# Experts' tiles moved into attention's program, between the last batch's rows and norms

## The edit

`experts` is gone as a program. A class `Experts` issues the same work from inside `attend`, on memory that `attend` has stopped using: weights in Q and K (four buffers, each filled by four DMAs of 512 KB), rows in V, hidden values in PT, sums in Z and R, PSUM in the banks of the scores and of the values. SyncE starts the weights of tiles 0 to 3 and the first rows while the last batch still runs. The list `tail` is cut in two: up to the last unit's turns it runs as before, with the turn of tile 0's rows put in ahead of the last unit's chain on the engines; the rest is dealt out behind the tiles, in numbers given by SIZES. ScalarE's table is changed for each of the two inverse roots.

```diff
+class Experts:
+    ROWS, NGROUP, NW, HALVES, NF = 4, -(-NTILE // 4), 4, 2, FF // P
+    HOME = (6144, 7168), (2048, 5120), (3072, 4096), (0, 1024)
...
+        self.w1 = lent["Q"][:].rearrange("p h t -> p (h t)").bitcast(F32)
+        self.w2 = lent["K"][:].rearrange("p h t -> p (h t)").bitcast(F32)
+        self.rows = [lent["V"][:, k].rearrange("p n h w -> p (n h w)").rearrange("p (n c) -> p n c", c=C) for k in range(2)]
+        self.xT = lent["early"][:].rearrange("p (k c t) -> p k c t", k=2, c=CK)
+        self.hT = [lent["PT"][:, k, 0:2, :].rearrange("p h q -> p (h q)").rearrange("p (f t) -> p f t", t=P) for k in range(2)]
+        self.yrow = [lent["PT"][:, k, 2, 0:C] for k in range(2)]
+        self.x, self.acc = (lent["Z"][:, k, 0:NT * C].rearrange("p (n c) -> p n c", c=C) for k in range(2))
+        self.back = [lent["R"][:, k, 0:NT * C].rearrange("p (n c) -> p n c", c=C) for k in range(2)]
...
+        self.hid = [lent["sB"][0][:, 0, :], lent["sB"][0][:, 1, :], lent["sB"][1][:, 0, :]]
+        self.yp = lent["sB"][1][:, 1, :]
+        self.xb = lent["oB"]
...
+    def load(self, sp, t):
+        i = t % self.NW
+        if t >= self.NW:
+            sp.wait_ge(self.mixed, t - self.NW + 1)
+        e = sp.value_load(self.route["own"][0:1, t:t + 1], min_val=0, max_val=NE - 1)
+        for k in range(2):
+            for m, w in enumerate((self.w1, self.w2)):
+                sp.dma_start(w[:, self.HOME[i][k]:self.HOME[i][k] + FF],
+                             self.io["w12"][bass.ds(e, 1), :, (2 * m + k) * FF:(2 * m + k + 1) * FF]
+                             .rearrange("o p f -> (o p) f")).then_inc(self.w_here[i], 16)
+    def load_rows(self, sp, k):
+        t0, t1 = self.ROWS * k, min(self.ROWS * (k + 1), NTILE)
+        if k >= 2:
+            sp.wait_ge(self.turned, self.ROWS * (k - 1))
+        sp.dma_start(self.rows[k % 2][:, 0:t1 - t0, :],
+                     self.route["xs"][t0 * P:t1 * P, :].rearrange("(n p) c -> p n c", p=P)) \
+            .then_inc(self.rows_here[k % 2], 16)
...
+    def store(self, sp, t):
+        sp.wait_ge(self.copied, t + 1)
+        sp.dma_start(self.route["ys"][t * P:(t + 1) * P, :], self.yrow[t % 2]).then_inc(self.y_sent[t % 2], 16)
...
+    def turn_rows(self, pe, t):
+        k = t // self.ROWS
+        pe.wait_ge(self.rows_here[k % 2], 16 * (k // 2 + 1))
+        if t:
+            pe.wait_ge(self.xt_ready, t)
+        for c in range(CK):
+            m = pe.transpose(self.xb[:, c * P:(c + 1) * P], self.rows[k % 2][:, t % self.ROWS, c * P:(c + 1) * P], self.ident[:])
+        m.then_inc(self.turned, 1)
+    def first(self, pe, t, q):
+        y, i = 2 * t + q, t % self.NW
+        if q == 0:
+            pe.wait_ge(self.xt_ready, t + 1)
+            pe.wait_ge(self.w_here[i], 64 * (t // self.NW + 1))
+        if y >= 3:
+            pe.wait_ge(self.gelu, y - 2)
+        for k in range(4):
+            f = 4 * q + k
+            for c in range(CK):
+                m = pe.matmul(self.hid[y % 3][:, k * P:(k + 1) * P],
+                              self.w1[:, self.HOME[i][c] + f * P:self.HOME[i][c] + (f + 1) * P],
+                              self.xT[:, t % 2, c, :], start=(c == 0), stop=(c == CK - 1))
+        m.then_inc(self.hidden, 1)
+    def second(self, pe, t):
+        i = t % self.NW
+        pe.wait_ge(self.gelu, 2 * t + 2)
+        if t:
+            pe.wait_ge(self.copied, t)
+        for f in range(self.NF):
+            at = self.HOME[i][f // 4] + f % 4 * C
+            m = pe.matmul(self.yp[:, 0:C], self.hT[t % 2][:, f, :], self.w2[:, at:at + C],
+                          start=(f == 0), stop=(f == self.NF - 1))
+        m.then_inc(self.mixed, 1)
+    def gelus(self, act, t, q):
+        if t >= 2:
+            act.wait_ge(self.mixed, t - 1)
+        act.wait_ge(self.hidden, 2 * t + q + 1)
+        act.activation(self.hT[t % 2][:, 4 * q:4 * q + 4, :].rearrange("p f t -> p (f t)"), self.hid[(2 * t + q) % 3],
+                       ACT.Gelu).then_inc(self.gelu, 1)
...
+    def copy_xt(self, dve, t):
+        dve.wait_ge(self.turned, t + 1)
+        if t >= 2:
+            dve.wait_ge(self.hidden, 2 * (t - 2) + 2)
+        dve.tensor_copy(self.xT[:, t % 2].rearrange("p c t -> p (c t)"), self.xb[:, 0:C]).then_inc(self.xt_ready, 1)
+    def copy_y(self, dve, t):
+        dve.wait_ge(self.mixed, t + 1)
+        if t >= 2:
+            dve.wait_ge(self.y_sent[t % 2], 16 * (t // 2))
+        dve.tensor_copy(self.yrow[t % 2], self.yp[:, 0:C]).then_inc(self.copied, 1)
...
+        CHAINED = ("log_sum", "log_distance", "inverse", "row_bias", "hyp_exp")
+        cut = tail.index(("turn", NU - 1, 0, 0))
+        finish = [item for item in tail[:cut] if item[0] not in CHAINED] + [("x_turn", 0), ("x_copy", 0)]
+        finish += [item for item in tail[:cut] if item[0] in CHAINED]
+        SIZES, waiting = (3, 2, 2, 2, 1) + (3,) * (NT - 1) + (2, 2, 2, 2, 0, 2, 2, 2, 2), tail[cut:]
+        for t in range(NTILE + 1):
+            if t < NTILE:
+                finish += [("first", t, 0), ("gelu", t, 0), ("first", t, 1), ("gelu", t, 1)]
+            if t + 1 < NTILE:
+                finish += [("x_turn", t + 1), ("x_copy", t + 1)]
+            if t:
+                finish += [("second", t - 1), ("y_copy", t - 1)]
+            take = SIZES[t] if t < len(SIZES) else 0
+            finish, waiting = finish + waiting[:take], waiting[take:]
+            if t == len(SIZES):
+                finish += [("expert_bias",)]
+        assert not waiting
...
+            sp.wait_ge(valued.sem, valued.at(B - 1, 11))
+            ex.load(sp, 0)
+            sp.wait_ge(valued.sem, valued.at(B - 1, 23))
+            ex.load(sp, 1)
+            sp.wait_ge(spread_out, 16 * NCOL)
+            ex.load_rows(sp, 0)
+            ex.load_rows(sp, 1)
+            sp.wait_ge(wide_full.sem, wide_full.at(B - 1, wide[last_argument]))
+            ex.load(sp, 2)
+            sp.wait_ge(valued.sem, valued.at(B - 1, NQ - 1))
+            ex.load(sp, 3)
+            sp.wait_ge(d_inv.sem, d_inv.at(B - 1, NU - 1))
+            sp.wait_ge(mid_sent.sem, mid_sent.at(0))
+            ex.load_mixed(sp)
+            for t in range(NTILE):
+                if t + ex.NW < NTILE:
+                    ex.load(sp, t + ex.NW)
+                if t % ex.ROWS == 2 and t // ex.ROWS + 2 < ex.NGROUP:
+                    ex.load_rows(sp, t // ex.ROWS + 2)
+                ex.store(sp, t)
+            ex.store_out(sp)
...
-            for item in tail:
-                do(B, B - 1, item, tail_wide)
+            for item in finish:
+                if item[0] == "x_turn":
+                    if item[1] == 0:
+                        pe.wait_ge(o_copied.sem, o_copied.at(B - 1, 5))
+                    ex.turn_rows(pe, item[1])
+                elif item[0] == "first":
+                    if item[1:] == (0, 0):
+                        pe.wait_ge(prob.sem, prob.at(B - 1, 2 * NQ - 1))
+                    ex.first(pe, *item[1:])
+                elif item[0] == "second":
+                    ex.second(pe, item[1])
+                else:
+                    do(B, B - 1, item, tail_wide)
-            for item in tail:
-                do(B - 1, item)
+            for item in finish:
+                if item[0] == "gelu":
+                    if item[1:] == (0, 0):
+                        act.wait_ge(valued.sem, valued.at(B - 1, NQ - 1))
+                        act.preload_act_table_set("gelu_and_others")
+                    ex.gelus(act, *item[1:])
+                elif item[0] == "inverse_root":
+                    act.preload_act_table_set("natural_log_exp_and_others")
+                    do(B - 1, item)
+                    act.preload_act_table_set("gelu_and_others")
+                else:
+                    do(B - 1, item)
+            act.preload_act_table_set("natural_log_exp_and_others")
+            ex.roots(act)
...
-            for item in tail:
+            for item in finish:
                 do(B, B - 1, item)
+            ex.gather(pool)
...
-            for item in tail:
-                do(B, B - 1, item, tail_wide)
-def experts(nc, io, x_mid, route):
...
-        NW = 6
-        ROWS = ((0, 2), (2, 8), (8, NTILE))
...
+            for item in finish:
+                if item[0] == "x_copy":
+                    if item[1] == 0:
+                        dve.wait_ge(o_moved.sem, o_moved.at(B - 1))
+                    ex.copy_xt(dve, item[1])
+                elif item[0] == "y_copy":
+                    ex.copy_y(dve, item[1])
+                elif item[0] == "expert_bias":
+                    ex.add_bias(dve)
+                else:
+                    do(B, B - 1, item, tail_wide)
+            for a in range(ex.HALVES):
+                ex.mix(dve, a)
+                ex.normalize(dve, a)
...
-        experts(nc, io, x_mid, route)
```

(168 more changed lines are left out.)

## The computation

```python
def _L0_attn_ref(x, ...):          # 6 dot heads, 4 hyperbolic heads, 6 cosine heads, causal
    ...
    return y @ proj_w.T + proj_b

def _L0_ffn_ref(x, scores, expert_weights, expert_indices, w1, w2, bias):
    xf = x.reshape(-1, hs)
    flat_idx = expert_indices.reshape(-1)
    order = jnp.argsort(flat_idx)
    tok = order // top_k
    xs = xf[tok]
    h = gelu(ragged_dot(xs, w1, tokens_per_expert))
    ys = ragged_dot(h, w2, tokens_per_expert)
    ys = ys * flat_w[order][:, None]
    out = zeros_like(xf).at[tok].add(ys)
    return out.reshape(sl, bs, hs) + bias

x = layernorm(x + _L0_attn_ref(x, ...))
x = layernorm(x + _L0_ffn_ref(x, ...))    # the kernel runs the experts for the 1024 tokens of batch 0
```

## Baseline

| | us |
|---|---|
| median of 3 runs | 2009.93 (2007.54 to 2014.39) |
| the profiled execution's own time | 2006.02 |
| its span | 2004.4 |
| TensorE busy | 1614.2 (81%) |
| ScalarE busy | 1387.3 (69%) |
| VectorE busy | 1196.0 (60%) |
| GpSimd busy | 754.7 (38%) |
| DMA queue q1, share of 16 engines | 35.4% |

### Its profile

One profiled execution on the slowest core, in us unless ns is written; L12 is line 12 of the kernel. 1 busy time (PEld: TensorE's weight loads), 2 busy tenths in 40 slices (PEclk: granted clock), 3 DMA queues, 4 the chain that ended last, 5 costly groups with the idle time before them and its releaser, 6 DMA issues. The chain is left out here.

```text
span 2004.4 us, 38754 instructions
## 1 busy us (share of the span) xinstructions
PE 1614.2 (81%) x13082; PEld 910.1 (45%) x13082; DVE 1196.0 (60%) x3014; ACT 1387.3 (69%) x1456; POOL 754.7 (38%) x369
## 2 busy tenths in 40 slices
PE   8999847877977997798689779977977896628993
PEld 4665513433433443444344334433443443418993
DVE  5877746535865775576568657665865775521013
ACT  3665648986887888788788978987897888401110
POOL 3334434343443543443343335334343655300003
PEclk9999969978998998999899889988998998859997
DMA  4699741452055005504420650254055101149862
GB/s 169 198 245 291 217 126 33 99 88 47 2 86 138 14 13 95 119 12 73 98 67 2 107 119 12 34 95 108 2 86 132 44 21 43 43 184 412 314 232 74
DMA packets 66080, 215.18 MB, mean 107 GB/s; under 512 B 16945, under 2 KB 26801, under 8 KB 57105
## 3 DMA queue, kind: packets, MB, share of 16 engines
q1 hardware_dynamic: 56704, 179.35, 35.4%
q0 software_dynamic: 9200, 33.43, 5.6%
HBM read 144.14 MB, written 68.58 MB: 106 GB/s over the span
## 5 line engine op out<-in xcount | busy, mean ns | idle before, releaser
L1152 ACT ACTIVATE a_PT<-a_s 128x1024 f32<-128x1024 f32 (+3 forms) x576 | 459.8, 810 | 151.4 <-PE a_s L971 86.4
L1230 POOL TENSOR_TENSOR a_Z<-a_Z,a_R 128x2182 f32<-128x2182 f32 x64 | 290.1, 4534 | 451.8 <-ACT a_R L1164 445.0
L968 PE MATMUL a_s<-Q,K 96*128 96x512 bf16 (+7 forms) x1152 | 329.1, 350 | 105.2 <-ACT a_PT L1152 75.6
L1227 POOL TENSOR_TENSOR a_R<-a_Z 128x2182 f32<-128x2182 f32 x64 | 245.0, 3828 | 244.1 <-DVE a_Z L1342 206.4
L1350 DVE TENSOR_REDUCE a_mx<-a_w 128x1 f32<-128x512 f32 (+2 forms) x576 | 307.4, 550 | 45.6 <-PE a_w L996 39.2
L983 PE MATMUL a_o<-a_PT,a_V 128*32 128x512 f32 (+3 forms) x2304 | 268.8, 541 | 79.3 <-ACT a_PT L1152 48.2
L1342 DVE TENSOR_SCALAR_CACHE_REDUCE a_Z<-a_w 128x512 f32<-128x512 f32 (+7 forms) x384 | 202.9, 528 | 112.5 <-PE a_w L1011 66.4
L1028 PE MATMUL a_w<-a_ident,a_R 128*128 128x128 f32 (+1 forms) x1152 | 207.4, 307 | 39.4 <-DVE a_PTh L1396 21.3
L1396 DVE COPY a_PTh<-a_w 128x512 f32<-128x512 f32 (+1 forms) x256 | 158.4, 622 | 109.8 <-PE a_w L1028 107.5
L996 PE MATMUL a_w<-K,Q 96*128 96x512 bf16 (+2 forms) x576 | 188.5, 333 | 28.4 <-DVE a_mx L1350 12.0
L968 PEld LDWEIGHTS a_s<-Q,K 99*128 99x128 bf16 (+1 forms) x1152 | 110.8, 103 | 200.6 <-ACT a_PT L1152 110.8
(11 more groups left out here) (164 smaller groups left out, 2530.0 us busy)
## 6 DMA issues: line engine op xcount, KB each, us to landing
e_w<-in_w SPq DMA_DIRECT2D x23, 2048.0 KB, 8.5
qk_parts<-p_parts SPq DMA_DIRECT2D x128, 192.0 KB, 3.3
Q<-qk_parts SPq DMA_DIRECT2D x144, 128.0 KB, 5.3
K<-qk_parts SPq DMA_DIRECT2D x144, 128.0 KB, 8.0
v_rows<-p_vt SPq DMA_DIRECT2D x8, 2048.0 KB, 9.7
a_V<-v_rows SPq DMA_DIRECT2D x32, 512.0 KB, 9.4
p_xT<-in_xt SPq DMA_DIRECT2D x8, 1024.0 KB, 8.0
a_X<-in_x POOLq DMA_DIRECT2D x8, 1024.0 KB, 13.2
```

Source lines behind the costliest of these rows:

```text
L968: m = pe.matmul(sB[x % 2][:, i, 0:w], Kb[0:r, h, P * j:P * j + P], Qb[0:r, h, t0:t0 + w], start=True, stop=not diag)
L1152: act.activation(PT[:, u % 2, 2 * k:2 * k + 2, 0:w], sB[x % 2][:, :, 0:w], ACT.Exp, scale=scale_of(GROUPS[g][2 * k])).then_inc(prob.sem, 1)
L1227: pool.tensor_tensor(r, z, z, ALU.mult).then_inc(z_sq.sem, 1)
L1230: pool.tensor_tensor(z, z, r, ALU.add).then_inc(z_sum.sem, 1)
```

## Expected

Where the change acts, order was taken to bound the kernel, then TensorE: 1731 + 17 + 167 = 1915, plus 32 for the end and 3 for slow start gives 1950; with 5.5 above the span, some 1956 us, range 1948 to 1971.

## Measured

New time over old: 0.9709, so faster.

| | before | changed | 
|---|---|---|
| median | 2011.95 us (2007.54 to 2014.39, 4 runs) | 1950.68 us (1949.06 to 1957.16, 4 runs) |
| profiled execution, its own time | 2006.02 us | 1950.01 us |
| its span | 2004.4 us | 1948.4 us |
| TensorE busy | 1614.2 us | 1608.7 us |

The ratio is 0.9709, with an interval of 0.9677 to 0.974: 2.9% faster, 58.5 us by the ratio, 61.3 us by the medians, 56.0 us by the two spans. TensorE does the same 13082 matmuls; its busy time falls by only 5.5 us. So nearly all that was won was time in which TensorE stood idle.

The account below looks back on a forecast made before the run.

Parts of the forecast that it names:

- The start is bound by order, not by an engine, and the tiles by TensorE at 7.25 us: After the last batch's norms TensorE does 1.1 us of work between 1753 and 1794; only from 1837 is it the limit.
- Behind the norms, the kernel before ran its first tiles at the pace of the weight loads: First experts' tiles, before 1837: TensorE busy 36.3 of 43 us with the DMA engines full.
- Tile 0 starts near 1731: First tile, needing attention's last exponentials and a turned tile of rows, expected near 1731, where TensorE's path begins.
- 17 us for the turns and projections: Interleaved work among the tiles: 17 us on TensorE, taken from its busy time in 1731 to 1753 before the change.
- 167 us for the tiles: Experts' tiles on TensorE: 23 tiles at 7.25 us each cost 167 us however they are placed.
- 3 us for a slow start: Addition to the summed 1947 us: 3 us for a lower clock at the start and small waits.
- An end of 32 us: Behind the last tile: row store, gathers, mixing and norm take 32 us, the same as before.
- Four weight buffers are enough: Weight loads with four buffers instead of six: 14.5 us available, 8.0 us to land in the steady stage, so hidden.
- The measured time lies 5.5 us above the span: Whole kernel: 5.5 us from profiled span to measured time, taking the forecast from 1950 to some 1956 us.
- The strongest way to the other side: First four tiles: loads sharing with norms' stores land after about 24 us, adding 54 us, ending at 2012; slower: chance 0.03.

## Review

### Why the prediction was right, and where a term missed

The prediction was 1956 us with a range of 1948 to 1971 and 0.95 for faster; 1950.68 was measured, inside the range and 5 us under the named time. The mechanism held. One reading of the kernel before was wrong, and of the sum's terms the way from the span to the measured time was off by most.

**The main cause is that the experts' tiles now run on TensorE while the last batch's rows and norms are finished on the other engines.** TensorE was idle for 52.1 us between 1731 and 1973 before, and for 1.4 us between 1731 and 1916 now. Taking the change apart goes in four steps from 319.1 us to 262.8 us, counted from the store of batch 6's rows to `x_mid` inside the loop to the end. Each of these times but the changed kernel's rests on one profile:

- One program in place of two, with constants and first rows already on the chip and no store held behind loads: 12.3 us.
- Weights started inside the last batch: 13.9 us when nothing is interleaved, against loads that wait for the end of the second norm. In the interleaved kernel it is 8.6 us, against loads that wait only for the last unit's chain.
- Norms and stores between tiles 13 and 20 instead of ahead of tile 0: 20.8 us.
- Turns, sums and projections between tiles 0 and 12: 9.3 us.

Interleaving is thus 30 of the 56 us. The medians agree: with projections, norms and stores all ahead of the tiles the kernel took 1987.63 us, ratio 0.9863 to the kernel before, against 0.9709 with all of the change, which is 31 us. With the weights late it took 1957.04 us, ratio 0.9725, so by the medians the early weights are worth 3 us, with intervals that overlap. Late weights and no interleaving together took 1999.07 us, ratio 0.993.

Point by point:

- *The start is bound by order, not by an engine, and the tiles by TensorE at 7.25 us.* This held. A tile takes 7.25 us in the changed kernel too, and TensorE is busy for 162.4 of the 163 us from 1753 to 1916. The Trainium skill, "Perfetto Trace Analysis", section Optimization Strategy, says that a kernel can have regimes with different most-contended engines and that interleaving them can help; this trace agrees, with 30 us.
- *Behind the norms, the kernel before ran its first tiles at the pace of the weight loads.* This reading was wrong but for tile 0, which waited 5.67 us for its weights up to 1794.15. Between 1794 and 1837 the kernel started tiles 1 to 4 every 7.25 us, with the DMA engines full. The one wait in it, 6.22 us at 1836.90, was for a store of tile 0's result that SyncE had issued behind seven sets of weights (at 1824.99) and that took 11.0 us to land. The sum did not suffer, as it took 7.25 us for all tiles. The kernel that keeps only the single program has no such wait and gains 7.8 us there.
- *Tile 0 starts near 1731.* It started at 1733.43, 2.4 us late, which the sum had at nothing. The loop's end has a gap of 5.17 us on TensorE where the kernel before had 2.09, see the last section.
- *17 us for the turns and projections, 167 us for the tiles, 3 us for a slow start.* From the first product at 1733.43 to the end of the last at 1916.56 are 183.1 us, where the terms gave 187. The 167 was exact (23 x 7.25 = 166.8). The first product took 5.46 us instead of 3.57: the granted clock was 0.50, the lower of its two levels (1.2 GHz, the other is 2.4), until 1736 and 1.00 from 1737 on, and TensorE had stood for 5.17 us shortly before it. That leaves some 14.4 us for the interleaved work. The 17 was TensorE's busy time for the same 146 matmuls in a stage with a granted clock of 0.92 and short waits between them, which made it too large by 2.5 us.
- *An end of 32 us.* It took 31.8.
- *Four weight buffers are enough.* They are. The pieces land after 6.2 and 7.3 us (medians), a whole set after some 9 us, with 14.5 us to spend, also beside the 1 MB store to `x_mid`, which took 12.1 us itself. TensorE's longest wait among the tiles was 0.8 us, and none was for weights.
- *The measured time lies 5.5 us above the span.* This term missed: the median came out 2.3 us above the span (1950.68 against 1948.4), and 3 us of the miss are this. The span itself was forecast as 1950, 1.6 us off, and that in part by luck: the late start (+2.4), the interleaved work and first product that were put too high (-3.9) and the end (-0.2) nearly cancel. An execution lies only 1.6 us above its own span (2006.02 against 2004.4, 1950.01 against 1948.4). The rest of the 5.5 us was that the profiled execution of the kernel before happened to be quicker than its median run, which has no reason to repeat.

The strongest way to the other side was loads that land only after 24 us, 54 us more in all. (Added to 1956 that is 2010, not the 2012 that it gave.) It did not come near: no load of the tiles' stage took TensorE's time.

### What to carry to other kernels

When one stage leaves the busiest engine idle because it is a chain of small steps, and the next stage needs only that engine, count the idle time in a table by stage: it bounds what such a change can give (52 us here, of which 51 came, 30 of them by the interleaving itself). A full DMA queue beside an idle engine does not show that the engine waits for the loads: here the one wait among the first tiles was for a store issued behind them, so follow the wait to what ended it. What a part is worth depends on what stands in its place: early loads were worth 8.6 us against loads just behind the loop's last chain and 13.9 us, in a kernel with nothing interleaved, against loads behind the norms. And compare kernels from a common event on, where an unchanged loop in front of it varies by as much as the part in question.

### What the runs showed of the hardware

Beside loads that ran ahead, two unrelated things at the end of the last batch were slower, which was not expected.

The first is the gap on TensorE behind the loop, with nothing that the profile shows to wait for: 2.09, 2.21 and 2.48 us in the three profiles without loads in flight at that point, 5.10, 5.17, 5.69 and 5.78 us in the four where the 2 MB for tile 3 were issued just before. The Trainium skill, "Runtime: NRT & Kernel Launch", section Instruction fetch mechanics, says that an engine's sequencer streams its instructions by DMA through a queue of its own, and that a taken branch out of the current window has to wait for such a fetch. A fetch that waits beside 2 MB of weights would look like these rows. The trace shows more. In each of the seven profiles one packet of a DMA queue of the kind `instruction` starts near this point, and TensorE resumes 1.3 to 1.6 us after it ends. The DMA view of the kernel before from 1723.00 to 1723.50 (queue, kind, packets, MB, share of the 16 engines):
```profile
q8 instruction: 1, 0.02, 12.8%
```
The changed kernel from 1726.50 to 1727.00:
```profile
q8 instruction: 1, 0.02, 12.4%
```
The shares are 1.0 us of one engine in both, so the packet itself was not slower; it started later. In the three profiles without loads it starts 0.1 to 0.3 us ahead of the end of TensorE's last product, in the four with loads 2.6 to 3.4 us behind that end. No row names the engine, so that the packet is TensorE's fetch, and that the loads delay it, is inferred. The gap lies on the chain to tile 0's first product and is 3 us longer than in the kernel before. A later start of tile 3's load, which might give these back, was not tried.

The second is the store of batch 6's final rows, which GpSimd has to see landed before it reloads the same tile. GpSimd's timeline of the kernel before, the store and the reload behind it:
```profile
1709.94 0.99 POOL L1211 DMA_DIRECT2D out<-a_X  x1 [7.49 <-PE a_w L1040]
...
1715.71 0.95 POOL L1214 DMA_DIRECT2D a_X<-in_x  x1 [0.91 <-DMA out<-a_X]
```
The changed kernel:
```profile
1710.44 0.99 POOL L1468 DMA_DIRECT2D out<-a_X  x1 [7.72 <-PE a_w L1271]
...
1719.85 0.96 POOL L1471 DMA_DIRECT2D a_X<-in_x  x1 [4.55 <-DMA out<-a_X]
```
With projections, norms and stores all ahead of the tiles:
```profile
1720.37 0.99 POOL L1467 DMA_DIRECT2D out<-a_X  x1 [7.75 <-DVE a_X L1727]
...
1732.21 0.95 POOL L1470 DMA_DIRECT2D a_X<-in_x  x1 [6.98 <-DMA out<-a_X]
1733.18 4.80 POOL L1486 TENSOR_TENSOR a_Z<-a_Z,a_R 128x2182 f32<-128x2182 f32 x1
```
From the store's issue to the reload's are 5.8 us without early loads (5.77, 5.76, 5.75) and 9.3 to 11.8 us with them (9.41, 9.33, 11.26, 11.84). The store alone landed after 8.8 us in the changed kernel and after 5.2 us with the weights late. GpSimd works in order, so its next addition, which ScalarE's last chain waits for, came 3.1 us later in the last kernel (1733.18 - 1695.49 = 37.7 us after the store to `x_mid`, against 34.6 with the weights late), and 0.6 us later in the changed one (35.3). The Trainium skill, "DMA: Bandwidth & Descriptors", section Queues, rings and completion order, says that each DMA engine takes turns between its queues packet by packet; a store on GpSimd's queue that shares the engines with a deep queue of loads would be slowed as these rows show. That this is the reason is inferred; the rows show only the times.
